# Pairwise dot products on one core: x loaded by halves straight into the two tiles that TensorE reads, and the flat output copied from x in memory

## The edit

The eight slots and the stage become two slots `tile_x[0]` and `tile_x[1]`, which PE reads directly. SyncE's queue loads each tile in two halves, each half with a semaphore of its own, and loads the half of tile t once PE has transposed that half of tile t - 2. GpSimd copies nothing any more and only stores the pairs. The flat part of the output no longer comes from SBUF: ScalarE's (ACT's) queue copies it from x in memory to the output in 13 transfers. The first copies 512 rows and is issued when the second half of tile 0 has landed; then three of 128 rows follow in each group, one behind ScalarE's copies of each of the group's first three tiles. The loops of PE, VectorE and ScalarE are otherwise as they were.

```diff
--- before
+++ after
@@ -10,13 +10,12 @@
 GROUP = 4
 ROW = 32
 SUPER = 4
-X_SLOTS = 8
 BANK = 512
 
 
 def build(nc, x, out):
     batches, feats, dim = x.shape
-    assert dim == P and feats <= ROW and GROUP * ROW == P and batches % (P * X_SLOTS) == 0
+    assert dim == P and feats <= ROW and GROUP * ROW == P and batches % (P * SUPER) == 0
     flat = feats * dim
     n_pairs = feats * (feats - 1) // 2
     firsts = feats - 1
@@ -36,6 +35,10 @@
     pair_at = [f * firsts - f * (f - 1) // 2 for f in range(feats)]
     fills = units * (SUPER + 1)
 
+    flat_each = SUPER - 1
+    flat_first = batches - P * flat_each * supers
+    flat_copies = 1 + flat_each * supers
+
     with ExitStack() as ctx:
         def sb(name, shape):
             return ctx.enter_context(nc.sbuf_tensor(name, shape, F32))
@@ -44,8 +47,7 @@
             return ctx.enter_context(nc.semaphore(name))
 
         ident = sb("ident", [P, P])
-        tile_x = [sb(f"tile_x{s}", [P, feats, dim]) for s in range(X_SLOTS)]
-        stage = [sb(f"stage{s}", [P, feats, dim]) for s in range(2)]
+        tile_x = [sb(f"tile_x{s}", [P, feats, dim]) for s in range(2)]
         xT = [sb(f"xT{s}", [P, P, feats]) for s in range(2)]
         gram = sb("gram", [used, SUPER * groups, firsts])
         pairs = sb("pairs", [P, GROUP, n_pairs])
@@ -56,11 +58,9 @@
 
         ident_zero = sem("ident_zero")
         consts_ready = sem("consts_ready")
-        first_half = sem("first_half")
-        x_loaded = [sem(f"x_loaded{s}") for s in range(X_SLOTS)]
-        x_stored = [sem(f"x_stored{s}") for s in range(X_SLOTS)]
-
-        staged = sem("staged")
+
+        x_loaded = [[sem(f"x_loaded{s}_{h}") for h in range(2)] for s in range(2)]
+        flat_stored = sem("flat_stored")
         tr_filled = sem("tr_filled")
 
         tr_copied = [sem(f"tr_copied{s}") for s in range(2)]
@@ -91,36 +91,17 @@
 
         @block.sync
         def _(sp):
-            def load(t):
-                sp.dma_start(tile_x[t % X_SLOTS][:], rows(x, t)).then_inc(x_loaded[t % X_SLOTS], 16)
-
-            def load_again(t):
-                sp.wait_ge(staged, 2 * (t - X_SLOTS + 1))
-                sp.wait_ge(x_stored[t % X_SLOTS], 16 * (t // X_SLOTS))
-                load(t)
-
-            def store(t):
-                if t == 0:
-                    sp.wait_ge(first_half, 16)
-                sp.wait_ge(x_loaded[t % X_SLOTS], 16 * (t // X_SLOTS + 1))
-                dst = rows(out, t)[:, 0:flat].rearrange("p (f d) -> p f d", f=feats)
-                sp.dma_start(dst, tile_x[t % X_SLOTS][:]).then_inc(x_stored[t % X_SLOTS], 16)
-
-            for h, landed in enumerate((first_half, x_loaded[0])):
-                f0, f1 = half_cut[h], half_cut[h + 1]
-                sp.dma_start(tile_x[0][:, f0:f1, :], x[0:P, f0:f1, :]).then_inc(landed, 16)
-            for t in range(1, X_SLOTS):
-                load(t)
-            for t0 in range(0, tiles - X_SLOTS, SUPER):
-                for t in range(t0, t0 + SUPER):
-                    store(t)
-                for t in range(t0, t0 + SUPER):
-                    load_again(t + X_SLOTS)
-            for t in range(tiles - X_SLOTS, tiles):
-                store(t)
+            for t in range(tiles):
+                for h in range(2):
+                    if t >= 2:
+
+                        last_use = t - 2
+                        fill = fill_at(last_use % SUPER, 2 * h + 1)
+                        sp.wait_ge(tr_filled, fills * (last_use // SUPER) + fill + 1)
+                    f0, f1 = half_cut[h], half_cut[h + 1]
+                    sp.dma_start(tile_x[t % 2][:, f0:f1, :], rows(x, t)[:, f0:f1, :]).then_inc(x_loaded[t % 2][h], 16)
             sp.wait_ge(pairs_stored, 16 * supers)
-            for s in range(X_SLOTS):
-                sp.wait_ge(x_stored[s], 16 * (tiles // X_SLOTS))
+            sp.wait_ge(flat_stored, 16 * flat_copies)
 
         @block.gpsimd
         def _(pool):
@@ -132,34 +113,14 @@
             pool.wait_ge(ident_zero, 1)
             nc.gpsimd.affine_select(out=ident[:], in_=ident[:], compare_op=ALU.not_equal, fill=1.0, base=0,
                                     pattern=[[-1, P]], channel_multiplier=1).then_inc(consts_ready, 1)
-
-            def copy_to_stage(t):
-                if t >= 2:
-                    before = t - 2
-                    pool.wait_ge(tr_filled, fills * (before // SUPER) + fill_at(before % SUPER, units - 1) + 1)
-                for h in range(2):
-                    if t == 0 and h == 0:
-                        pool.wait_ge(first_half, 16)
-                    elif t == 0 or h == 0:
-                        pool.wait_ge(x_loaded[t % X_SLOTS], 16 * (t // X_SLOTS + 1))
-                    f0, f1 = half_cut[h], half_cut[h + 1]
-                    nc.gpsimd.tensor_copy(stage[t % 2][:, f0:f1, :],
-                                          tile_x[t % X_SLOTS][:, f0:f1, :]).then_inc(staged, 1)
-
-            def store_pairs(s):
+            for i in range(supers):
                 for u in (units - 2, units - 1):
-                    wait_fill_copied(pool, s, fill_at(SUPER, u))
-                dst = out[bass.ds(s * P * SUPER, P * SUPER)].rearrange("(t b) n -> t b n", b=GROUP)
+                    wait_fill_copied(pool, i, fill_at(SUPER, u))
+                dst = out[bass.ds(i * P * SUPER, P * SUPER)].rearrange("(t b) n -> t b n", b=GROUP)
                 pool.dma_start(dst[:, :, flat:flat + n_pairs], pairs[:]).then_inc(pairs_stored, 16)
-
-            for t in range(tiles):
-                if t % SUPER == 2 and t > SUPER:
-                    store_pairs(t // SUPER - 1)
-                copy_to_stage(t)
-                if t % SUPER == SUPER - 1 and t > SUPER:
-                    pool.wait_ge(pairs_stored, 16 * (t // SUPER))
+                if i + 1 < supers:
+                    pool.wait_ge(pairs_stored, 16 * (i + 1))
                     pool.sem_inc(pairs_free, 1)
-            store_pairs(supers - 1)
 
         @block.tensor
         def _(pe):
@@ -170,11 +131,11 @@
             def transpose_unit(i, h, m, u):
                 fill = fill_at(m, u)
                 if u % 2 == 0:
-                    pe.wait_ge(staged, 2 * SUPER * i + 4 * h + 2 * m + u // 2 + 1)
+                    pe.wait_ge(x_loaded[m][u // 2], 16 * (SUPER // 2) * i + 16 * h + 16)
                 wait_slot_free(i, h, fill)
                 for half, (f0, f1) in enumerate(halves(u)):
                     for f in range(f0, f1):
-                        last = nc.tensor.transpose(tr_ps[fill % 2][:, half, f - f0, :], stage[m][:, f, :], ident[:])
+                        last = nc.tensor.transpose(tr_ps[fill % 2][:, half, f - f0, :], tile_x[m][:, f, :], ident[:])
                 last.then_inc(tr_filled, 1)
 
             def gram_products(i, h, m, u):
@@ -216,7 +177,7 @@
                         gram_products(i, h, 1, u)
                 turn(i)
 
-        def run_copies(eng, copy, me):
+        def run_copies(eng, copy, me, copy_flat=None):
             def copy_transposes(i, m, u):
                 fill = fill_at(m, u)
                 if u == 0:
@@ -258,6 +219,8 @@
                             for v in (2 * u, 2 * u + 1):
                                 copy_transposes(i, m + 1, v)
                         copy_blocks(i, m, u)
+                    if copy_flat is not None and m < flat_each:
+                        copy_flat(flat_first + P * (flat_each * i + m), P)
                 copy_turn(i)
 
         @block.vector
@@ -268,7 +231,13 @@
 
         @block.scalar
         def _(act):
-            run_copies(act, nc.scalar.copy, 1)
+            def copy_flat(row, count):
+                act.dma_start(out[bass.ds(row, count)][:, 0:flat],
+                              x[bass.ds(row, count)].rearrange("p f d -> p (f d)")).then_inc(flat_stored, 16)
+
+            act.wait_ge(x_loaded[0][1], 16)
+            copy_flat(0, flat_first)
+            run_copies(act, nc.scalar.copy, 1, copy_flat)
 
 
 def kernel(r_embeddings):
```

## What the kernel has to compute

```python
# embeddings: (2048, 27, 128) float32, B = 2048
interactions = jnp.einsum('bfd,bgd->bfg', embeddings, embeddings)
flat_interactions = interactions[:, _TRIU_I, _TRIU_J]      # 351 pairs f < g
flat_embeddings = embeddings.reshape(B, -1)                # 27 * 128 = 3456
return jnp.concatenate([flat_embeddings, flat_interactions], axis=1)
```

## Baseline

| | before |
|---|---|
| time, median of 3 runs | 161.34 us (161.08 to 162.09) |
| profiled execution, its own time | 161.33 us |
| its span | 159.5 us |
| PE busy | 111.5 us (70%) |
| PE weight load busy | 102.1 us (64%) |
| VectorE / ScalarE busy | 56.1 us / 58.9 us |
| GpSimd busy | 55.0 us (34%) |
| mean DMA rate over the span | 374 GB/s |
| mean granted clock of PE | 0.896 |

### Its profile

The page is one execution under the profiler, slowest core; times in us unless marked ns, Lnnn a source line. Parts: engine busy times, 40 slices in busy tenths (PEclk is TensorE's granted clock), DMA queues, the critical chain, the costliest instruction groups (busy, mean ns, idle before and its releaser), DMA issues.

```text
span 159.5 us, 10067 instructions
## 1 busy us (share of the span) xinstructions
PE 111.5 (70%) x4632; PEld 102.1 (64%) x4632; DVE 56.1 (35%) x148; ACT 58.9 (37%) x124; POOL 55.0 (34%) x42
## 2 busy tenths in 40 slices
PE   0099730429997979899797998997899899730000
PEld 0098630328897869888786997997789789620000
DVE  4024500001751656066155525543563364320000
ACT  3035410001742576176238435543764374310000
POOL 1438880000464046626602780078186100010000
PEclk9999995555899999999999999999999999995555
DMA  5999999999999999999999999999999999964000
GB/s 162 434 433 433 434 412 427 433 347 406 433 412 416 433 419 416 432 426 423 419 419 423 417 405 436 433 409 423 430 418 396 415 419 409 426 269 168 28 26 17
DMA packets 5527, 59.59 MB, mean 374 GB/s; under 512 B 592, under 2 KB 592, under 8 KB 1552
## 3 DMA queue, kind: packets, MB, share of 16 engines
q1 hardware_dynamic: 4752, 56.63, 85.4%
q0 software_dynamic: 768, 2.88, 4.7%
HBM read 28.31 MB, written 31.19 MB: 373 GB/s over the span
## 4 chain that ended last, share of the span: by engine, by line
PE 66%; issue 11%; ACT 5%; DMA 3%; DVE 2%; POOL 1%; POOLq 0%; DVEq 0%
PE tr_ps L177 34%; PE gram_ps L190 25%; PE tr_ps L202 7%; ACT xT L227 4%; DMA tile_x<-in_x_dram 3%; DVE pairs L249 2%; ACT gram L236 1%; POOL stage L146 1%; POOLq L39 0%; DVEq L39 0%; DVEq L252 0%; POOLq L80 0%
## 5 line engine op out<-in xcount | busy, mean ns | idle before, releaser
L146 POOL COPY stage<-tile_x 128x1792 f32<-128x1792 f32 (+1 forms) x32 | 51.3, 1632 | 54.6 <-PE tr_ps L177 44.6
L177 PE MATMUL tr_ps<-ident,stage 128*128 128x128 f32 x432 | 58.7, 293 | 12.5 <-POOL stage L146 7.8
L177 PEld LDWEIGHTS tr_ps<-ident,stage 128*128 128x128 f32 x432 | 51.4, 150 | 17.2 <-issue 10.5
L227 ACT COPY xT<-tr_ps 128x512 f32<-128x512 f32 x64 | 40.5, 641 | 53.8 <-PE tr_ps L177 52.3
L227 DVE COPY xT<-tr_ps 128x384 f32<-128x384 f32 x64 | 36.1, 564 | 58.7 <-PE tr_ps L177 57.2
L190 PE MATMUL gram_ps<-xT 128*26 128x26 f32 x4096 | 40.5, 194 | 12.9 <-issue 12.9
L190 PEld LDWEIGHTS gram_ps<-xT 128*26 128x26 f32 x4096 | 38.1, 105 | 16.3 <-issue 15.9
L202 PE MATMUL tr_ps<-ident,gram 122*128 122x122 f32 x104 | 14.0, 286 | 4.0 <-ACT gram L236 3.4
L202 PEld LDWEIGHTS tr_ps<-ident,gram 122*128 122x128 f32 x104 | 12.6, 204 | 5.2 <-issue 3.8
L153 POOL DMA_DIRECT2D out_dram<-pairs x4 | 3.0, 745 | 32.0 <-DVE pairs L249 32.0
L236 ACT COPY gram<-gram_ps 122x416 f32<-122x416 f32 x16 | 8.1, 506 | 16.0 <-PE gram_ps L190 16.0
## 6 DMA issues: line engine op xcount, KB each, us to landing
out_dram<-tile_x SPq DMA_DIRECT2D x16, 1728.0 KB, 35.5
tile_x<-in_x_dram SPq DMA_DIRECT2D x15, 1728.0 KB, 19.6
out_dram<-pairs POOLq DMA_DIRECT2D x4, 702.0 KB, 13.6
tile_x<-in_x_dram SPq DMA_DIRECT2D x1, 896.0 KB, 5.1
tile_x<-in_x_dram SPq DMA_DIRECT2D x1, 832.0 KB, 6.7
```

Source lines behind the costliest of these rows:

```text
L146: nc.gpsimd.tensor_copy(stage[t % 2][:, f0:f1, :], tile_x[t % X_SLOTS][:, f0:f1, :]).then_inc(staged, 1)
L177: last = nc.tensor.transpose(tr_ps[fill % 2][:, half, f - f0, :], stage[m][:, f, :], ident[:])
L227: copy(xT[m % 2][:, :, f0:f1], tr_ps[fill % 2][:, me, 0:f1 - f0, :].rearrange("p f b -> p b f")).then_inc(tr_copied[fill % 2], 1)
```

## Timing with the edit

New time over old: 1.0339, so slower.

The changed kernel takes 166.61 us (median of 4 runs, 166.1 to 167.73) beside 161.21 us of the kernel before (160.68 to 162.09): ratio 1.0339, 95% interval 1.0262 to 1.0415, slower. The profiled execution took 166.1 us with a span of 164.3 us.

What follows compares the result with a forecast made beforehand. Loads and copies sharing the DMA queues at 420 GB/s bound the middle groups, PE the last: 53 + 62.4 + 28.8 = about 144 us. With the 18.5 us tail, span 162.7; plus 1.8, 164.5 us, between 151 and 174.

Steps and rivals of the forecast that it cites:

- GpSimd's copies: GpSimd engine: 51 us of copies go, and with them the 1.7 us of the first copy ahead of PE.
- The groups: Middle groups: 13.1 MB each at 420 GB/s, 31.2 us, so PE waits for loads; last group PE's 28.8 us.
- The tail: After PE's end: the old kernel's 18.5 us, most of it the last pairs store of 13.6 us, stays.
- The way to the other side: Queues: copies avoiding SBUF leave spare room, first group shrinks to 35 us, about 148 us total; faster by over 1% 0.34.
- Two slots: Loads of x: reach is lost, at most two tiles ahead instead of eight slots' far reach; no separate size.

## Review

### Why the prediction came true, and where it did so for the wrong reasons

**The outcome.** 164.5 us and slower was forecast; 166.6 us came (161.2 before). The main cause is that the copies of the flat output stand in the same 16 DMA engines beside loads that PE needs at once. With the copies left out the changed kernel took 142.35 us and PE waited for no load after the first; with them it waited 13.2 us more, and the last half tile landed at 148.6 us. Behind it came 10 us of PE's last transposes, products and turn, and 5.6 us for the last pairs. The copies put alone into the kernel before, with its eight slots and its stage kept, were enough to slow it to 166.1 us. In the kernel before the last load had landed at 115.9 us, PE ended at 141.0 us by its own pace, and what filled the queues last were stores that nothing waits for. A transfer is done only with the last of its 16 engines, and one engine lagged: 7.9 us of the 13.2 are waits for it alone (6.6 of 14.6 and 2.0 of 10.1 in two more traces of the same transfers).

**GpSimd's copies, worth 1.7 us at the start and nothing later: right.** 51 us of them went, the kernel got slower, and though PE's first transpose ran at 5.9 us instead of 7.8, the first group's turn ended at 55.9 us, beside 54.6 before and a forecast of 53 us.

**The groups: the direction was right, the term too small.** The forecast divided a group's 13.1 MB by 420 GB/s: 31.2 us for the second and third group, and PE's own 28.8 us for the last. They took 33.2, 36.5 and 33.1 us, and PE's turn ended at 158.7 us instead of 144.2, 14.5 us later than forecast, 2.9 of them in the first group. Three things were left out. First, the rate of the old trace did not hold: copies from memory and loads in pieces of 7 KB together moved 377 GB/s from 14 to 30 us. Second, the last group was taken as free of queueing, though a copy issued at 138.3 us stood beside its last load: that half tile was 11.9 us on the way, and PE waited for it. Third, PE waits for the latest engine and not for the mean of the 16: with the copies' source in SBUF the mixture ran at 424 GB/s, yet that kernel still took 164.1 us, and all of its 11.3 us of waits after the start lay between the fifteenth and the last count of a load.

**The tail: the term was wrong, and it cancelled the other.** The forecast kept 18.5 us behind PE's end, "most of it the last pairs store of 13.6 us". That reading was the mistake. The pairs store was a median over four stores, three of them in full queues; after the change the last one landed 4.1 us after its issue, and 5.6 us passed in all. In the kernel before fifteen engines had done the pairs store 5.6 us after PE's end as well; the rest of the 18.5 us was flat stores on one DMA engine that had fallen 14.4 us behind the others: from 147 to 160 us the queues moved 23 GB/s at a share of 0.06, which is one engine of 16. That the time came out within 2.1 us was luck: 14.5 us too little in the groups met 12.9 us too much in the tail (span 162.7 forecast, 164.3 measured).

**The way to the other side: its premise failed.** It was that copies which never touch SBUF leave room in the queues. They took the same engine time as the loads (45.0% and 45.2%). The 148 us it named is close to the 142.35 us of the kernel without any copies.

**Two slots: not enough to explain it.** The forecast held that two slots lose reach. Two slots alone were enough at 142.35 us, and the old eight slots with the stage, beside the same copies, took 166.1 us. There reach did give PE's own pace in the group after the first (29.0 us); each later wait was for one engine that was 5.5 to 16.4 us late. What reach is worth beside copies is therefore open. What differs from the kernel before in both is the order: there eight whole tiles went ahead of the first store, while copies from 7.8 us on take turns with every load. The turns were packet by packet: 299 packets of copies beside 301 of loads, so 31% of the bytes for loads whose pieces are half as long, and 48% when the copies were cut to the same length. (By this rule of the Trainium skill, "DMA: Bandwidth & Descriptors", section "Queues, rings and completion order", each DMA engine goes round the queues that have work, a packet at a time; the trace agrees, with the counts just given. Whether the page's packet, of several descriptors, is the one that the profile counts, no run here shows.) That cut moved the time little, 164.5 us beside 165.3: loads landed sooner on fifteen engines, and PE's 11.2 us of waits after the start were all for the last one.

**Order against bytes: settled by half.** With the 512-row copy moved behind the last load, PE ended at 149.7 us instead of 158.7, so the order moves PE's end, here by the first group alone. The time was 176.5 us, since the queues stood a quarter empty from 8 to 40 us and had to copy at 338 GB/s later. An order that keeps loads first and the queues full too was not tried, and neither were copies behind the loads on the loads' own queue. So a rival stands: that the latest engine's part of the bytes sets the end in any order. No run with all the bytes had a span under 158.7 us. Why one DMA engine falls behind is open too: the traces do not name the engine, and its lag grew to 14.4 us in the kernel before, 16.4 us with eight slots and copies, 8.1 and 8.6 us with the source in SBUF and with half rows, and stayed within 4.0 us in the changed kernel, where the mixture moved at 377 GB/s; without copies it stayed within 0.3 us.

### What to carry to other kernels

Before moving output off the engines' path, ask in which order the queues will carry it: bytes that nothing waits for belong behind the loads, and a copy on a second queue did not stand behind them here but took every other packet. Judge a change of transfers by when the last load that feeds computation lands and what must still follow it, not by the bytes or the rate alone, and compare the fifteenth of the 16 counts with the last before you blame the rate. And look at what really ends the span: a low rate at the end of a trace with a DMA share near 1/16 was one late engine here, not the last transfer that was issued.

### What the runs showed of the hardware that was not expected

- One of the 16 DMA engines can run late while the others are level. Under full queues its part of a transfer came 14.4 us after the fifteenth engine's (flat store of the last tile, before) and 16.4 us (last load, eight slots with copies); a transfer counts as landed only with it. (The Trainium skill, "DMA: Bandwidth & Descriptors", section "Why a DMA increments its semaphore by 16 and not by 1", says that only the full count of 16 means that all data landed; the traces agree, 15 counts stood at 125.3 us where the copy to the stage waited until 141.7.) With the source in SBUF and with half rows, every wait of PE after the start was for this last count.
- Copies from memory to memory with only a store of pairs beside them moved 338 GB/s. Copies and loads together moved 377 GB/s where the copies had two thirds of the bytes (13.8 KB packets beside loads of 7 KB), 425 GB/s where they had 54% (13.8 KB beside 13.8 KB) and 415 GB/s where they had 52% (7 KB beside 7 KB); from SBUF, with two thirds of the bytes, 424 GB/s. Whether the share or the size of the packets sets the rate, these runs do not separate.
- The three waits for issue in PE's first products follow the load on the queues: 13.5 us in total beside copies, 12.9 us in the kernel before, 8.4 us with the first copy moved to the end, 7.1 us without copies. Three of the instruction queue's four transfers of 16 KB fall between 10 and 36 us of the changed kernel. In all four kernels each of the three waits ends 1.2 to 1.6 us after one of these transfers, which itself takes 0.9 to 1.1 us, so the code of the loop seems to stand in line too.
- Splitting a row into two touching pieces inside one transfer changed no packet (7,638 in both kernels); two transfers did.
- After PE had waited 5.6 us for a load, its granted clock was 0.50 (1.2 GHz) from 98.9 to 102.2 us, and 14 transposes took 3.25 us instead of 1.75: late data cost PE more than the wait.
